# Softmax attention on one core: value matmuls of 32 columns, and an unread score matmul where no maximum is left to run ahead

## The chip, the cores and the metric

The kernel runs on one core of one Trainium2 chip. The time is the device time of one execution in microseconds (us); lower is better. The kernel before took 3046.71 us (median of 3 runs, 3046.7 to 3048.19). Its engines, by the names of the profile: PE is the matrix engine (PEld its weight loads), DVE the vector engine, ACT the scalar engine, POOL the general one, SP the engine that issues most DMAs.

## The reference

The program is a network of two transformer layers over 8 sequences of 512 tokens with 128 channels. Each of the two layers begins with a full softmax attention of 16 heads of 8 dimensions, and it is this part that the change touches. Cut to what matters:

```python
# layer 0; layer 1 differs in how q and k are normalised, not in the attention itself
attn = jnp.einsum('bhqd,bhkd->bhqk', q, k) * scale      # B, 16 heads, 512 x 512
attn = jax.nn.softmax(attn, axis=-1)
out = jnp.einsum('bhqk,bhkd->bhqd', attn, v)
out = jnp.transpose(out, (0, 2, 1, 3)).reshape(B, N, C)
...
x = x + ga * (out @ w_proj + b_proj)                    # b_proj in layer 0 alone
```

What follows in layer 0 is a mixture of 8 experts, and in layer 1 a local attention with its feed-forward part, twice. All of it is float32.

## The kernel before, in words

A loop runs four times; each turn handles two sequences ("slots"). A turn is: attention(0), the experts, attention(1), two local layers. So there are eight passes through `attention` in a run, and each is built alike.

In `attention(l)` the work is cut into 8 groups n (two slots by four groups of 4 heads) and each group into 4 tiles t of 128 tokens, 32 blocks (n, t) in all. In a block PE does three kinds of matmul:

- `score_for_max` (L868): queries of a tile against all 512 keys of one head, 48 rows of the array, 128 columns, bf16, into one of banks 0 to 2. DVE takes the row maximum from it (L1585). Four to a block.
- `score_minus_max` (L881): the same product transposed, keys of a tile against all 512 queries, 51 rows: three rows more bring in minus the maximum. Into bank 3, 4 or 6; ACT takes the exponential of it (L1248). Four to a block.
- `weigh_values` (L897): the four heads' values and a column of ones, 128 rows by 16 columns each, float32, against the exponentials of the block before. The four go to four strips of 32 partitions of bank 5, of which 16 are written; the profile shows each as two matmuls. ACT copies the bank out once in four blocks (L1264).

The operands of the two kinds of score lie in two halves of the rows of the array: a head's `half` is `hh // 2`. `TURN = (2, 3, 0, 1)` makes `score_minus_max` take the halves in the other order than `score_for_max`, so that the neighbours in the program always lie on different halves.

The maxima run ahead of their use: block (n, t) computes the maximum for the block 7 further on (`AHEAD` is 28 scores). So in the last 7 of the 32 blocks of each pass nothing is left for `score_for_max`, and these blocks hold the scores minus maximum, the value matmuls and the small "steps" of other work (L804 and the like) that the tables of `schedule()` put at fixed places. PE works through its instructions in the order in which they are written. `step("m", ...)` turns the maxima of the next group into rows, once per group.

Of the kernel before, what the change touches and what calls it, by code (L numbers as in the profile page):

```python
# [26 lines left out]
H, DH = 16, 8  # L27
GRP = 4
# [222 lines left out]
def adaln_kernel(nc, x, consts, sel, ones, att_w, moe_w, ffn_w, vec, cT, wmod, out):  # L251
    ctx = ExitStack()
    with ctx:
# [11 lines left out]
        bank = [banks[:, i, :] for i in range(8)]  # L265
# [65 lines left out]
        vaug = [part(NT * H * 16).rearrange("p (t h c) -> p t h c", t=NT, h=H) for u in range(SLOTS)]  # L331
# [219 lines left out]
        NU = SLOTS * NG  # L551
# [24 lines left out]
        def a_count(l, n, s):  # L576

            return l * (NU * 16 - AHEAD) + n * 16 + s

        def ahead_of(n, t):  # L580

            return divmod(NT * n + t + AHEAD // GRP, NT)

        def program(turn, only_head):
# [25 lines left out]
            with nc.Block() as block:  # L610
# [102 lines left out]
                def _(pe):  # L713
                    mm = nc.tensor.matmul
# [12 lines left out]
                    def score_operands(n, s):  # L727

                        t, hh = divmod(s, GRP)
                        half, pair = divmod(hh, 2)  # L730
                        rows_q = slice(HALF * half, HALF * half + KR)
                        return qst[rows_q, n, pair, t * 128:(t + 1) * 128], kst[rows_q, n, pair, :]
# [127 lines left out]
                    def attention(l):  # L860

                        def score_for_max(n, s):
                            i = a_count(l, n, s)
                            if s == 0:
                                stack_loaded(l, n)
                            if i >= 3:
                                pe.wait_ge(a_mx, i - 2)
                            mm(bank[i % 3][:, :], *score_operands(n, s), start=True, stop=True).then_inc(a_mm, 1)  # L868

                        def score_minus_max(n, t, k):  # L870

                            half, pair = divmod(TURN[k], 2)
                            v = l * NU * 16 + n * 16 + t * GRP + k
                            if n == 0 and t == 0 and k == 0:
                                pe.wait_ge(ones_rd, 32 * (l + 1))
                            if t == 0 and k == 0:
                                pe.wait_ge(m_row, 48 * (l * NU + n + 1))
                            if v >= 3:
                                pe.wait_ge(e_done, v - 2)
                            rows_k = slice(HALF * half, HALF * half + MR)  # L880
                            mm(bank[(3, 4, 6)[v % 3]][:, :], kst[rows_k, n, pair, t * 128:(t + 1) * 128],  # L881
                               qst[rows_k, n, pair, :], start=True, stop=True).then_inc(s_mm, 1)

                        def weigh_values(n, t):

                            u, g = divmod(n, NG)
                            v = n * 16 + t * GRP
                            pe.wait_ge(e_done, l * NU * 16 + v + GRP)
                            if t == 0:
                                if l or u:  # L890
                                    read(pe, "v", l, u)
                                if n == 0:
                                    pe.wait_ge(o_clear, l + 1)
                                else:
                                    pe.wait_ge(o_raw, l * NU + n)
                            for k, hh in enumerate(TURN):
                                r = mm(bank[5][32 * hh:32 * hh + 16, :], vaug[u][:, t, GRP * g + hh, :],  # L897
                                       pt[(v + k) % PTB], start=(t == 0), stop=(t == NT - 1))
                            r.then_inc(pv_done, 1)

# [14 lines left out]
                        for n in range(NU):  # L915
                            for t in range(NT):
                                later, i = ahead_of(n, t)
                                for k in range(GRP):
                                    if later < NU and k < 2:
                                        score_for_max(later, i * GRP + k)  # L920
                                    score_minus_max(n, t, k)
                                    if later < NU and k >= 2:
                                        score_for_max(later, i * GRP + k)
                                    if k == 1:
                                        for st in att_steps[l].get((n, t), [])[0:1]:
                                            step(*st)
                                if t == 1 and n + 1 < NU:
                                    step("m", l, n + 1)
                                if t:
                                    weigh_values(n, t - 1)  # L930
                                elif n:
                                    weigh_values(n - 1, NT - 1)
                                for st in att_steps[l].get((n, t), [])[1:]:
                                    step(*st)
# [1026 lines left out]
```

## Time and profile before

| | us |
|---|---|
| median of 3 runs | 3046.71 (3046.7 to 3048.19) |
| the profiled execution, its own time | 3064.91 |
| its span, first to last instruction | 3063.3 |
| mean granted clock of PE over the span | 0.850 of full speed |
| PE busy | 2454.2 (80%) |
| DVE busy | 1711.7 (56%) |
| ACT busy | 1704.0 (56%) |

The granted clock of PE has two levels in the trace: 1.00 is 2.4 GHz and 0.50 is 1.2 GHz; the number of a stretch is the mean over it. The page's rows of busy tenths show one digit for each of 40 equal slices of the span:

```profile
PE 2454.2 (80%) x13102; PEld 1190.2 (39%) x13102; DVE 1711.7 (56%) x3825; ACT 1704.0 (56%) x3827; POOL 540.9 (18%) x699
...
PEld 1226422535323732253522462235452255224444
DVE  2753574655384457556447436564736734747473
ACT  0464366766455436666726544676753643667564
```

No engine is busy all the time: PE is the busiest, and the other two wait for it by turns.

### The profile page before, as it was taken

What the parts mean: (1) busy time and instruction counts of PE and PEld (TensorE: products, weight loads), DVE (VectorE), ACT (ScalarE), POOL (GpSimd) and SP (SyncE); (2) the same over time, 40 slices, a digit from 0 to 9 for tenths busy, and PEclk for the clock granted to TensorE, in tenths of its full rate; (3) what the DMA queues carried; (4) which work ended last, traced back from release to release, by engine and by line L of the source; (5) the groups of instructions that cost most, each with busy time, mean ns of one, the idle gap of its engine ahead of it and who ended that gap; (6) DMA issues with size and microseconds to landing.
All of it is one profiled execution on the core that took longest, in us unless ns stands there. A gap on an engine that the chain in (4) does not pass through costs nothing. (4 is left out here: it accounts for less than half of the span.)

```text
span 3063.3 us, 40221 instructions
## 1 busy us (share of the span) xinstructions
PE 2454.2 (80%) x13102; PEld 1190.2 (39%) x13102; DVE 1711.7 (56%) x3825; ACT 1704.0 (56%) x3827; POOL 540.9 (18%) x699
## 2 busy tenths in 40 slices
PE   2789887877688988787868898878776898887777
PEld 1226422535323732253522462235452255224444
DVE  2753574655384457556447436564736734747473
ACT  0464366766455436666726544676753643667564
POOL 0112102121021211303002121130301122012210
PEclk9779778898888968889878896889887888779898
DMA  4201210000110121000011021000002012100000
GB/s 195 70 25 41 63 43 1 1 1 4 54 43 21 47 57 43 1 1 1 5 54 43 28 80 43 17 1 1 1 8 78 16 57 66 37 6 1 1 1 31
DMA packets 95302, 98.43 MB, mean 32 GB/s; under 512 B 12864, under 2 KB 79680, under 8 KB 94656
## 3 DMA queue, kind: packets, MB, share of 16 engines
q1 hardware_dynamic: 90992, 87.32, 9.2%
q0 software_dynamic: 4096, 8.40, 1.0%
q8 instruction: 118, 1.93, 0.3%
q14 instruction: 96, 0.79, 0.1%
HBM read 52.03 MB, written 42.86 MB: 31 GB/s over the span
## 5 line engine op out<-in xcount | busy, mean ns | idle before, releaser
L1248 ACT ACTIVATE stage_memory<-banks 128x512 f32<-128x512 f32 x1024 | 540.9, 599 | 309.4 <-PE banks L881 307.6
L1585 DVE TENSOR_REDUCE mx<-banks 128x1 f32<-128x512 f32 x912 | 570.1, 682 | 169.3 <-PE banks L868 167.8
L881 PE MATMUL banks<-stage_memory 51*128 51x512 bf16 x1024 | 369.1, 453 | 43.1 <-ACT stage_memory L1248 43.0
L897 PE MATMUL banks<-stage_memory 128*16 128x512 f32 x2048 | 326.9, 717 | 80.0 <-ACT stage_memory L1264 79.8
L868 PE MATMUL banks<-stage_memory 48*128 48x512 bf16 x912 | 344.1, 460 | 32.9 <-DVE mx L1585 15.4
L1351 ACT ACTIVATE stage_memory<-banks,lm,nrm 128x192 f32<-128x192 f32 (+1 forms) x512 | 248.8, 512 | 0.2
L1752 POOL TENSOR_TENSOR rs<-ve,mhalf 128x4 f32<-128x4 f32 x49 | 49.7, 1017 | 991.3 <-DVE ve L1424 986.6
L1778 POOL TENSOR_TENSOR stage_memory<-stage_memory,tab 128x512 f32<-128x512 f32 x128 | 162.7, 1272 | 349.6 <-ACT stage_memory L1309 325.6
L1696 DVE TENSOR_REDUCE lm<-banks 128x4 f32<-128x768 f32 (+1 forms) x128 | 112.5, 879 | 149.5 <-PE banks L1078 149.0
L868 PEld LDWEIGHTS banks<-stage_memory 48*128 48x128 bf16 x912 | 67.1, 98 | 302.8 <-DVE mx L1585 175.4
L1620 DVE TENSOR_TENSOR stage_memory<-stage_memory,banks 128x352 f32<-128x352 f32 (+1 forms) x144 | 78.9, 548 | 161.9 <-PE banks L961 61.8
L881 PEld LDWEIGHTS banks<-stage_memory 51*128 51x128 bf16 x1024 | 70.1, 98 | 221.4 <-ACT stage_memory L1248 156.4
L1047 PE MATMUL banks<-fw,SH 128*128 128x512 f32 x256 | 138.3, 623 | 20.8 <-DVE SH L1577 17.7
L1652 DVE TENSOR_TENSOR stage_memory<-banks,tab 128x512 f32<-128x512 f32 x128 | 85.0, 664 | 110.8 <-ACT stage_memory L1309 110.6
L1761 POOL CAST m<-mneg 16x128 bf16<-16x128 f32 x64 | 17.9, 279 | 727.8 <-issue 454.4
L848 PE MATMUL banks<-G,fw 128*128 128x512 f32 (+1 forms) x192 | 113.1, 689 | 28.5 <-DVE stage_memory L1510 13.5
L1078 PE MATMUL banks<-stage_memory 64*128 64x192 f32 (+1 forms) x1024 | 133.0, 387 | 0.0
L1113 PE MATMUL banks<-stage_memory 128*64 128x128 f32 x1024 | 100.5, 296 | 40.2 <-ACT stage_memory L1334 30.8
L1332 ACT ACTIVATE stage_memory<-banks 128x256 f32<-128x256 f32 x96 | 36.8, 384 | 169.6 <-PE banks L1096 166.9
L1274 ACT ACTIVATE stage_memory<-banks 128x352 f32<-128x352 f32 (+1 forms) x144 | 69.7, 484 | 107.7 <-PE banks L959 87.0
L1309 ACT ACTIVATE stage_memory<-banks 128x512 f32<-128x512 f32 x128 | 76.2, 595 | 92.7 <-PE banks L1047 92.2
L1709 DVE TENSOR_SCALAR stage_memory<-stage_memory,lrec 128x192 f32<-128x192 f32 (+1 forms) x512 | 124.8, 308 | 4.5
(228 smaller groups left out, 4787.5 us busy)
## 6 DMA issues: line engine op xcount, KB each, us to landing
stage_memory<-scr_parts SPq DMA_DIRECT2D x256, 96.0 KB, 2.6
scr_parts<-stage_memory SPq DMA_DIRECT2D x34, 384.0 KB, 2.6
scr_parts<-stage_memory SPq DMA_DIRECT2D x34, 256.0 KB, 2.9
stage_memory<-scr_x SPq DMA_DIRECT2D x24, 256.0 KB, 3.3
mw<-in_moe_w SPq DMA_DIRECT2D x1, 4900.0 KB, 21.7
scr_parts<-stage_memory SPq DMA_DIRECT2D x34, 128.0 KB, 2.8
scr_y<-stage_memory SPq DMA_DIRECT2D x8, 448.0 KB, 3.0
fw<-in_ffn_w SPq DMA_DIRECT2D x1, 3114.0 KB, 27.5
```

The source lines that it names most:

```text
L848: r = mm(o[0:GC[c], :], FW("w1", d)[:, w:w + GC[c]], G[u][:, :], start=True, stop=True)
L868: mm(bank[i % 3][:, :], *score_operands(n, s), start=True, stop=True).then_inc(a_mm, 1)
L881: mm(bank[(3, 4, 6)[v % 3]][:, :], kst[rows_k, n, pair, t * 128:(t + 1) * 128], qst[rows_k, n, pair, :], start=True, stop=True).then_inc(s ...
L897: r = mm(bank[5][32 * hh:32 * hh + 16, :], vaug[u][:, t, GRP * g + hh, :], pt[(v + k) % PTB], start=(t == 0), stop=(t == NT - 1))
L1047: mm(bank[m % 16 % 3][:, :], SH[u][:, t * 128:(t + 1) * 128], FW(n, d), start=True, stop=True).then_inc(f_main, 1)
L1078: r = mm(bank[2 * (w % 2) + par][:, j * 192 + lo:j * 192 + 192], qk[u][p:p + 64, f, t * 128:(t + 1) * 128], qk[u][p:p + 64, 4 + f, t * 128 ...
L1248: fn(pt[v % PTB], bank[(3, 4, 6)[v % 3]][:, :], ACT.Exp, scale=float(DH) ** -0.5) \
L1351: fn(pr[w % 3][:, par, j, 64 + lo:256], bank[2 * (w % 2) + par][:, j * 192 + lo:j * 192 + 192], ACT.Exp, scale=nrm[:, u, 1, t, h:h + 1], b ...
L1585: nc.vector.tensor_reduce(mx[n % 2][:, c:c + 1], bank[i % 3][:, :], axis=AX.X, op=ALU.max).then_inc(a_mx, 1)
L1696: link(nc.vector.tensor_reduce(lm[w % 3][:, :, :], s[:, :, :, lo:192], axis=AX.X, op=ALU.max))
L1709: r = ts(p, p, lrec[w % 3][:, par, j:j + 1], None, ALU.mult)
L1778: tt(heads(xt[m % 2]), heads(raw2[m % 2]), tab[:, d, 2 * (n == "k"), t, :].unsqueeze(1).to_broadcast([128, LH, LD]), ALU.mult) \
```

## The change

Two edits, both in the PE program of `attention`; no other engine's instructions change.

First, a value matmul takes 32 columns of the values instead of 16: its own head's 16 and the 16 that lie behind them in memory, which are the next head's. It writes all 32 partitions of its strip of bank 5; the second 16 are not used by what follows. The last head, whose neighbour would lie behind the end, keeps 16. So 15 of 16 value matmuls are wider.

Second, in the 7 blocks of a pass in which `ahead_of` gives a group past the last one, a matmul `unread_score` stands at each place at which `score_for_max` would stand. It is the score product of the block itself, 48 rows by 128 columns by 512, on the other half of the rows than the `score_minus_max` beside it. It writes bank 0 or 1, updates no semaphore, and nobody reads it. Ahead of the first of them PE waits until DVE has taken all maxima of the pass, since banks 0 and 1 are then free. That makes 28 of them in a pass and 224 in a run.

```diff
--- before.py
+++ after.py
@@ -867,6 +867,9 @@
                                 pe.wait_ge(a_mx, i - 2)
                             mm(bank[i % 3][:, :], *score_operands(n, s), start=True, stop=True).then_inc(a_mm, 1)
 
+                        def unread_score(n, s):
+                            mm(bank[s % GRP // 2][:, :], *score_operands(n, s), start=True, stop=True)
+
                         def score_minus_max(n, t, k):
 
                             half, pair = divmod(TURN[k], 2)
@@ -881,6 +884,10 @@
                             mm(bank[(3, 4, 6)[v % 3]][:, :], kst[rows_k, n, pair, t * 128:(t + 1) * 128],
                                qst[rows_k, n, pair, :], start=True, stop=True).then_inc(s_mm, 1)
 
+                        def rows_of(head):
+
+                            return 16 if head == H - 1 else 32
+
                         def weigh_values(n, t):
 
                             u, g = divmod(n, NG)
@@ -894,7 +901,9 @@
                                 else:
                                     pe.wait_ge(o_raw, l * NU + n)
                             for k, hh in enumerate(TURN):
-                                r = mm(bank[5][32 * hh:32 * hh + 16, :], vaug[u][:, t, GRP * g + hh, :],
+                                head = GRP * g + hh
+                                m, a = rows_of(head), (t * H + head) * 16
+                                r = mm(bank[5][32 * hh:32 * hh + m, :], vaug[u].rearrange("p t h c -> p (t h c)")[:, a:a + m],
                                        pt[(v + k) % PTB], start=(t == 0), stop=(t == NT - 1))
                             r.then_inc(pv_done, 1)
 
@@ -915,12 +924,17 @@
                         for n in range(NU):
                             for t in range(NT):
                                 later, i = ahead_of(n, t)
+                                beside = score_for_max
+                                if later >= NU:
+                                    if (later, i) == (NU, 0):
+                                        pe.wait_ge(a_mx, a_count(l, NU, 0))
+                                    later, i, beside = n, t, unread_score
                                 for k in range(GRP):
-                                    if later < NU and k < 2:
-                                        score_for_max(later, i * GRP + k)
+                                    if k < 2:
+                                        beside(later, i * GRP + k)
                                     score_minus_max(n, t, k)
-                                    if later < NU and k >= 2:
-                                        score_for_max(later, i * GRP + k)
+                                    if k >= 2:
+                                        beside(later, i * GRP + k)
                                     if k == 1:
                                         for st in att_steps[l].get((n, t), [])[0:1]:
                                             step(*st)
```

How the order moves on PE, at two places. The first is the beginning of the first block without maxima, (6, 1) of attention(0). L881 of before is L884 of after, L897 is L906, and L871 is the unread score. Before:

```order
L897 MATMUL banks<-stage_memory 16x512 [waits e_done]
L897 MATMUL banks<-stage_memory 16x512 x3
L881 MATMUL banks<-stage_memory 128x512 [waits e_done] x2
L816 MATMUL banks<-mw,H0 128x8 [waits ln_h,step_read1]
L816 MATMUL banks<-mw,H0 128x8 x3
L881 MATMUL banks<-stage_memory 128x512 [waits e_done] x2
```

After:

```order
L906 MATMUL banks<-stage_memory 32x512 [waits e_done]
L906 MATMUL banks<-stage_memory 32x512 x3
L871 MATMUL banks<-stage_memory 128x512 [waits a_mx]
L884 MATMUL banks<-stage_memory 128x512 [waits e_done]
L871 MATMUL banks<-stage_memory 128x512
L884 MATMUL banks<-stage_memory 128x512 [waits e_done]
L816 MATMUL banks<-mw,H0 128x8 [waits ln_h,step_read1]
L816 MATMUL banks<-mw,H0 128x8 x3
L884 MATMUL banks<-stage_memory 128x512 [waits e_done]
L871 MATMUL banks<-stage_memory 128x512
L884 MATMUL banks<-stage_memory 128x512 [waits e_done]
L871 MATMUL banks<-stage_memory 128x512
```

The rows after the values show one new wait, for `a_mx`, on the first unread score, and then one unread score beside each score minus maximum; the step with the gate's product (L816) stays in the middle of the block.

The second place is two blocks without any step, (6, 3) into (7, 0) and (7, 1). Before:

```order
L897 MATMUL banks<-stage_memory 16x512 [waits e_done]
L897 MATMUL banks<-stage_memory 16x512 x3
L881 MATMUL banks<-stage_memory 128x512 [waits e_done,m_row]
L881 MATMUL banks<-stage_memory 128x512 [waits e_done] x3
L897 MATMUL banks<-stage_memory 16x512 [waits e_done]
L897 MATMUL banks<-stage_memory 16x512 x3
L881 MATMUL banks<-stage_memory 128x512 [waits e_done] x4
```

After:

```order
L906 MATMUL banks<-stage_memory 32x512 [waits e_done]
L906 MATMUL banks<-stage_memory 32x512 x3
L871 MATMUL banks<-stage_memory 128x512
L884 MATMUL banks<-stage_memory 128x512 [waits e_done,m_row]
L871 MATMUL banks<-stage_memory 128x512
L884 MATMUL banks<-stage_memory 128x512 [waits e_done] x2
L871 MATMUL banks<-stage_memory 128x512
L884 MATMUL banks<-stage_memory 128x512 [waits e_done]
L871 MATMUL banks<-stage_memory 128x512
L906 MATMUL banks<-stage_memory 32x512 [waits e_done]
L906 MATMUL banks<-stage_memory 32x512 x3
```

The unread scores carry no wait. In each block the first two stand ahead of their neighbour and the last two behind it, so the last one stands between the block's last score and the value matmuls (L906, 32 columns instead of 16).

## Rows read from the trace of the kernel before

**Rows 1.** The page: its first line, and the granted clock in 40 slices.
```profile
span 3063.3 us, 40221 instructions
...
PEclk9779778898888968889878896889887888779898
```

**Rows 2.** Busy time by stretch: the stretches without maxima; PEclk is the granted clock.
```profile
core 0: us, PE busy (x) PEld busy (x) DVE busy (x) ACT busy (x) POOL busy (x), PEclk, DMA share, GB/s
198.00:232.80 34.80, 30.91 (x131) 6.42 (x129) 9.25 (x46) 17.58 (x35) 9.33 (x12) 0.59 0.15 44
946.40:973.80 27.40, 22.52 (x129) 6.15 (x129) 9.21 (x46) 17.42 (x35) 9.21 (x12) 0.88 0.06 20
2433.70:2467.90 34.20, 30.30 (x129) 6.31 (x129) 9.20 (x46) 17.53 (x35) 9.21 (x12) 0.60 0.15 45
481.00:507.70 26.70, 21.34 (x110) 4.37 (x104) 3.08 (x9) 16.59 (x33) 1.40 (x4) 0.81 0.00 1
1223.00:1255.60 32.60, 28.09 (x110) 4.62 (x110) 3.11 (x9) 16.63 (x33) 1.39 (x4) 0.58 0.00 1
1972.80:1999.70 26.90, 21.54 (x110) 4.43 (x111) 3.11 (x9) 16.64 (x33) 1.39 (x4) 0.81 0.01 1
```

**Rows 3.** The same view: the stretches of attention ahead of those, with maxima.
```profile
855.70:946.40 90.70, 78.23 (x450) 21.64 (x454) 69.84 (x120) 58.60 (x116) 16.82 (x33) 0.87 0.11 36
2347.60:2433.70 86.10, 73.59 (x450) 20.54 (x454) 69.58 (x120) 58.50 (x116) 16.81 (x33) 0.92 0.12 38
382.00:481.00 99.00, 84.81 (x464) 25.25 (x467) 72.39 (x127) 64.83 (x125) 9.36 (x25) 0.78 0.10 33
1126.40:1223.00 96.60, 81.87 (x464) 24.73 (x467) 72.10 (x127) 64.78 (x125) 9.35 (x25) 0.81 0.11 34
```

**Rows 4.** The same view: two stretches at half clock in the first attention.
```profile
187.20:197.40 10.20, 10.20 (x44) 2.84 (x43) 6.42 (x11) 5.38 (x10) 1.01 (x1) 0.50 0.01 1
204.20:232.80 28.60, 26.37 (x100) 4.65 (x98) 5.06 (x25) 13.73 (x26) 7.93 (x8) 0.50 0.18 54
```

**Rows 5.** Timeline, PE ahead of the second: start us, us, instruction [idle before].
```profile
203.00 1.05 PE L897 MATMUL banks<-stage_memory 128*16 128x512 f32 x8 [1.66 <-ACT stage_memory L1264]
```

**Rows 6.** Timeline of a block at full clock.
```profile
961.04 0.60 PE L881 MATMUL banks<-stage_memory 51*128 51x512 bf16 x3
...
961.47 2.06 ACT L1248 ACTIVATE stage_memory<-banks 128x512 f32<-128x512 f32 x4 [0.31 <-PE banks L881]
...
962.12 0.39 PE L881 MATMUL banks<-stage_memory 51*128 51x512 bf16 x1 [0.47 <-ACT stage_memory L1248]
...
962.44 1.05 PE L897 MATMUL banks<-stage_memory 128*16 128x512 f32 x8
...
963.42 0.60 PE L881 MATMUL banks<-stage_memory 51*128 51x512 bf16 x3
```

**Rows 7.** Timeline of another such block, at half clock.
```profile
1232.84 1.03 PE L881 MATMUL banks<-stage_memory 51*128 51x512 bf16 x3
...
1234.66 1.91 PE L897 MATMUL banks<-stage_memory 128*16 128x512 f32 x8
...
1236.50 1.03 PE L881 MATMUL banks<-stage_memory 51*128 51x512 bf16 x3
```

**Rows 8.** Timeline: a score with and a score without the maximum, together.
```profile
884.00 0.39 PE L868 MATMUL banks<-stage_memory 48*128 48x512 bf16 x1
884.00 0.39 PE L881 MATMUL banks<-stage_memory 51*128 51x512 bf16 x1
```

**Rows 9.** Timeline: the last two maxima, and the first block without any.
```profile
1972.79 1.28 DVE L1585 TENSOR_REDUCE mx<-banks 128x1 f32<-128x512 f32 x2
...
1973.70 0.60 PE L881 MATMUL banks<-stage_memory 51*128 51x512 bf16 x3
```

**Rows 10.** Groups by line and shape: busy us, mean ns of one, idle before.
```profile
L1113 PEld LDWEIGHTS banks<-stage_memory 128*64 128x64 f32 x1024 | 55.7, 143 | 80.8 <-ACT stage_memory L1334 56.1 <-issue 23.7
...
L897 PEld LDWEIGHTS banks<-stage_memory 128*16 128x16 f32 x2048 | 36.9, 97 | 179.1 <-ACT stage_memory L1248 117.1 <-issue 61.5
```

## The prediction

> **What bounds the kernel now.** I read the page first, then the busy time by stretch, then the timeline of single blocks, then the groups by line.
>
> The page gives a span of 3063.3 us and, in its row of the granted clock, slices from 6 to 9 tenths: PE is at half clock for a good part of the run [rows 1]. The two levels are 1.00 (2.4 GHz) and 0.50 (1.2 GHz), so a mean of 0.85 is 30% of the time at 0.50.
>
> The busy time by stretch shows where this costs most. I cut each of the eight passes of attention at the end of its last maximum; what follows are the seven blocks without maxima, called the tail here. The same tail has two lengths [rows 2]: in attention(0) 27.4 us at a granted clock of 0.88 (a second one in the third turn is like it) and 34.8 and 34.2 us at 0.59 and 0.60; in attention(1) 26.7 and 26.9 us at 0.81 and 32.6 us at 0.58 (in the second turn and, alike, in the fourth). The instructions are the same and ACT's busy time hardly moves, 17.42 against 17.58 us; PE's goes from 22.52 to 30.91 us. So half of the eight tails run nearly wholly at half clock and cost 6 to 7 us more for it.
>
> The timeline of a block without steps says how. At full clock the block takes 963.42 - 961.04 = 2.38 us: three scores start, ACT takes four exponentials in 2.06 us, the fourth score waits for the first exponential, and 1.05 us of value matmuls follow [rows 6]. At half clock it takes 1236.50 - 1232.84 = 3.66 us, with 1.91 us of value matmuls and 1.03 us in place of 0.60 for the three scores [rows 7]. PE and ACT take turns, so what PE loses is on the path: 1.28 us a block, 35% of the slow one.
>
> Ahead of the tail every score minus maximum has a score for the maximum beside it. These stretches run at 0.87 to 0.92 in attention(0) and 0.78 to 0.81 in attention(1) [rows 3] (of the four not shown, three equal one of these within 0.2 us, and the one of the first turn is 87.9 us at 0.89). They fall to half clock as well, but come back: in the first turn a stretch of 10.2 us at 0.50 ended with the pairs still running, while the next, in the tail, lasted from 204.2 us to its end, 28.6 us [rows 4]. Before it fell, PE had stood idle for 1.66 us for ACT's copy of bank 5 [rows 5]. What a pair has and a tail block has not is the second matmul, on the other half of the rows.
>
> **The change part by part.** All sums are against the profiled execution, whose own time is 3064.91 us (span 3063.3). The median of the timed runs is 3046.71, 18.2 us less; I carry a difference over as it is, scaled by 0.994, which changes nothing at this size.
>
> *224 unread scores, the clock.* They make a tail block on PE look as the blocks ahead of the tail do: each score minus maximum has a partner. I take it that the tail, too, then comes back from half clock. The four slow tails become like the quick ones: 34.8 - 27.4 = 7.4, 34.2 - 27.4 = 6.8, and twice 32.6 - 26.8 = 5.8, in all 25.8 us [rows 2]. The quick tails still hold time at half clock: a mean of 0.81 over 26.8 us is 0.38 of it, 10.2 us; 35% of that is 3.6 us. A mean of 0.88 over 27.4 us is 6.6 us, so 2.3 us. The fall behind the idle wait for ACT's copy will stay, since no matmul is added inside a wait; what can get shorter is the way back. I take a third of the 3.6 us for the four tails of attention(1), 4.8 us, and nothing for attention(0). Bounds of this second term: nothing, and all of it, 4 x 3.6 + 4 x 2.3 = 23.6 us.
>
> *224 unread scores, their own time.* A score with and one without the maximum start together and take 0.39 us each, as one alone does [rows 8, 6]. So the unread one costs nothing where it starts with its neighbour. The third score of a block loses something: before, it lay on the free half and started with the second (three in 0.60 us, two starts apart by 0.21); now it has to wait for the second unread one and starts 0.21 us later. It is hidden: its exponential is the third, and two exponentials, half of 2.06 us, lie ahead of it. The last unread score lies between the block's last score and the values, beside that score on the other half, and ends with it. I take 0. If the halves did not overlap for these, the first and the fourth score of each of 56 blocks would come 0.22 us later, 25 us in all; rows 8 speak against it, and nothing speaks for a time below nothing other than the clock.
>
> *The wait for the last maxima.* It is new, once a pass. DVE ends the last maxima at 1972.79 + 1.28 = 1974.07 us, and the first score of the tail started at 1973.70 [rows 9]; the other seven passes show the same distance. Behind the waiting matmul on PE stand the four scores and all that follows; ACT waits for the first of them. So 0.37 us on the path, eight times: 3.0 us. It could be hidden by the copy of bank 5 that PE waits for in the same block, but ACT does that copy behind these very exponentials. Bounds 0 and 3.0.
>
> *Values of 32 columns.* 960 of 1024 value matmuls are wider. The moving side stays at 512 columns, so the matmul time stays. The weight load grows. No row shows a load of 32 columns in float32; a load of 16 takes 97 ns and one of 64 takes 143 [rows 10], so by the line between them 16 more columns are 15 ns. Of a group of four only the first load is not covered by matmuls: 256 groups by 15 ns are 3.8 us. Bounds: 0, if the queue hides it, and 256 x 46 ns = 11.8 us, if 32 cost what 64 do. For the clock I give the width nothing: a value matmul fills its strip of the array and runs 1.05 us for the four as before. That can be wrong, and is the first rival.
>
> The sum: 25.8 + 4.8 - 0 - 3.0 - 3.8 = 23.8 us less, 3064.9 to 3041.1; against the median of 3046.7 that is 3023 us.
>
> **The rivals.**
>
> *The width raises the clock as well.* Then the blocks ahead of the tail gain too. At half clock they spend, by rows 3 and the first turn, 2 x (1 - clock) x length: 19 + 24 + 24 + 14 us in attention(0) and 44 + 37 + 44 + 37 us in attention(1), 243 us. If all of it went and each us gave back 35%, 85 us: about 2938 us; half of it, 2981. For it: the value matmuls are the longest PE work of a block, 1.05 of 2.38 us [rows 6], and use half of the columns of their strips. Against: the tail at full clock stays there with them as they are, and the trace has no wider ones to compare.
>
> *The clock does not follow the unread scores.* They start and end with their neighbours, so they add almost nothing to PE's busy time. Then only the costs are left: 3.0 + 3.8 = 6.8 us, 3053 us, and it is slower. It decides if the slow tails stay at 0.58 to 0.60. For it: in the slow tails PE is busy for 28.09 of 32.6 us, 86%, and in the quick ones 21.34 of 26.7, 80% [rows 2], so PE already looks busy. Against: the pairs ahead of the tail come back [rows 4].
>
> The Trainium skill ("TensorE: Matmul & The Clock Gate", section on what is actually happening) says that the gate is set by how busy the PE has been recently. Read as busy time, the rule gives this rival, since the unread scores add none; but the trace does not follow it in that reading, for the busier tails are the slow ones.
>
> *The gain is not in the timed runs, or is given back.* The profiled execution is 18.2 us longer than the median, as much as three slow tails. The timed runs may hold fewer of them, and moved by some us, the stretches ahead of the tail fall to half clock at other places: the same stretch took 90.7 and 86.1 us, and 99.0 and 96.6 [rows 3]. With 10 us to gain instead of 30, and 7 of cost, the time is 3043. For it: that difference of 18.2 us. Against: three timed runs within 1.5 us, so the clock's pattern is steady.
>
> **How the numbers follow.** The forecast has 0.62: 3023 us, its own range 3001 (all of the half clock gone, no cost of the loads: 25.8 + 23.6 - 3.0 = 46) to 3042 (second term 0, the loads 11.8, one slow tail less to win: 25.8 - 6.5 - 3.0 - 11.8 = 4.5). The width raising the clock has 0.13, the clock not following 0.09, the gain not there 0.16. A range of 2992 to 3047 holds nearly all of the first and the last and a little of the second. About 0.2%, 6 us, is what a measurement of this kernel can tell from no change: faster are the forecast but for its edge and the first rival, 0.62 + 0.13 and a little of the last, 0.77; the same, 0.14; slower, 0.09.
>
> **What would show each step.** In the profile after: the eight tails at 0.80 or more of the clock and none above 29 us (if some stay at 0.6, the second rival). A block without steps at 2.4 us with the unread scores in it; each unread score starting with its neighbour. The first of each tail waiting for DVE by some 0.4 us. The weight loads of the values near 112 ns and their groups still at 1.05 us. The stretches ahead of the tails where they were, 86 to 99 us; if they are much shorter, the first rival is right. The forecast is wrong if the tails are quick and the time is not, or the reverse.

## The result and the profile after

The kernel after takes 3029.32 us (median of 20 runs, 3010.26 to 3041.54) against 3046.7 us for the kernel before on the same chip (20 runs, 3028.25 to 3067.1). The ratio is 0.9937, 95% interval 0.9919 to 0.9956, which is 19 us less (13 to 25 by the interval). Forecast were 23.8 us less and 3023 us, with a range of 2992 to 3047: right in its sign, and 5 to 6 us too large in its size, though 23.8 lies inside the interval. Later sets of runs on other chips have medians of their own for the kernel before (3043.98, 3047.94 and 3058.22 us), so each experiment is read by its ratio. The ratio leaves out runs that are more than 1.5% above the fastest of their kernel; for e4_same_half, where these are two of four, it is visibly smaller (1.018) than the quotient of the medians (1.026).

The profiled execution after has a span of 3008.3 us and is the shortest of its 20; the one of before, 3064.91 us, is longer than all but one of the 20 runs of before. Their difference of 55 us is therefore no measure of the change, and what follows compares stages and not spans. From the page of after, its first line and its row of the granted clock (before: [rows 1]):

```profile
span 3008.3 us, 40669 instructions
...
PEclk9799779898889968989879996899987898799998
```

The busy time by stretch of after, for the tails of the first attention(0), the first attention(1), the fourth attention(0) and the fourth attention(1) (columns as in [rows 2]; the other four are 27.9, 25.0, 27.8 and 25.0 us at 0.88 and 0.93):

```profile
core 0: us, PE busy (x) PEld busy (x) DVE busy (x) ACT busy (x) POOL busy (x), PEclk, DMA share, GB/s
196.20:224.10 27.90, 23.36 (x157) 6.70 (x157) 9.21 (x46) 17.44 (x35) 9.32 (x12) 0.88 0.07 22
469.00:494.00 25.00, 20.07 (x138) 4.69 (x138) 3.09 (x9) 16.62 (x33) 1.39 (x4) 0.93 0.01 1
...
2390.40:2415.50 25.10, 20.41 (x159) 5.93 (x157) 9.25 (x46) 17.43 (x35) 9.22 (x12) 1.00 0.07 23
2667.20:2692.30 25.10, 20.17 (x140) 4.79 (x139) 3.16 (x9) 16.69 (x33) 1.39 (x4) 0.93 0.01 1
```

No tail is longer than 27.9 us or below 0.88, where before four of eight took 32.6 to 34.8 us at 0.58 to 0.60 [rows 2]. PE holds 28 matmuls more in each and is yet busy for a shorter time than in the slow tails of before (23.36 against 30.91 us in the first), because it has more clock.

The timeline of the second attention(0)'s tail in after, PE alone, its head and one block up to the next wait for the copy of bank 5 (columns as in [rows 5]):

```profile
927.96 0.39 PE L871 MATMUL banks<-stage_memory 48*128 48x512 bf16 x1 [0.34 <-DVE mx L1599]
927.97 0.39 PE L884 MATMUL banks<-stage_memory 51*128 51x512 bf16 x1
...
940.18 0.39 PE L871 MATMUL banks<-stage_memory 48*128 48x512 bf16 x1
940.18 0.39 PE L884 MATMUL banks<-stage_memory 51*128 51x512 bf16 x1
940.41 0.38 PE L871 MATMUL banks<-stage_memory 48*128 48x512 bf16 x1
940.41 0.59 PE L884 MATMUL banks<-stage_memory 51*128 51x512 bf16 x2
940.62 0.38 PE L871 MATMUL banks<-stage_memory 48*128 48x512 bf16 x1
941.26 0.39 PE L884 MATMUL banks<-stage_memory 51*128 51x512 bf16 x1 [0.26 <-ACT stage_memory L1262]
941.27 0.39 PE L871 MATMUL banks<-stage_memory 48*128 48x512 bf16 x1
941.58 1.07 PE L906 MATMUL banks<-stage_memory 128*32 128x512 f32 x8
942.58 0.39 PE L871 MATMUL banks<-stage_memory 48*128 48x512 bf16 x1
...
945.71 0.71 PE L906 MATMUL banks<-stage_memory 128*32 128x512 f32 x4 [1.66 <-ACT stage_memory L1278]
```

The first unread score (L871) of the pass waits 0.34 us for DVE; the rest start with their neighbours (L884). The block from 940.18 to 942.58 takes 2.40 us against 2.38 without unread scores [rows 6]. The wait of 1.66 us for ACT's copy stands as it stood [rows 5].

Groups by line and shape of after (columns as in [rows 10]):

```profile
L871 PE MATMUL banks<-stage_memory 48*128 48x512 bf16 x224 | 72.5, 405 | 2.7 <-DVE mx L1599 2.7
...
L906 PEld LDWEIGHTS banks<-stage_memory 128*32 128x32 f32 x1920 | 43.1, 111 | 165.1 <-ACT stage_memory L1262 114.8 <-issue 49.8
```

The eight waits at the heads of the tails are 2.7 us together, and a value load of 32 columns takes 111 ns.

### The profile page after: what moved, and what is told of

The parts are those of the page before. It is cut to its first block and busy times, and to the rows that moved or that the text cites. A ratio compares the mean times of both kernels' runs of the same rounds, so it can differ in the third digit from the quotient of the medians.

```text
span 3008.3 us, 40669 instructions
## 1 busy us (share of the span) xinstructions
PE 2400.1 (80%) x13326; PEld 1182.8 (39%) x13326; DVE 1711.6 (57%) x3825; ACT 1705.6 (57%) x3827; POOL 541.2 (18%) x699
## 5 line engine op out<-in xcount | busy, mean ns | idle before, releaser
L884 PE MATMUL banks<-stage_memory 51*128 51x512 bf16 x1024 | 354.8, 428 | 39.7 <-ACT stage_memory L1262 39.4
L906 PE MATMUL banks<-stage_memory 128*32 128x512 f32 x2048 | 308.6, 676 | 81.5 <-ACT stage_memory L1278 80.9
L884 PEld LDWEIGHTS banks<-stage_memory 51*128 51x128 bf16 x1024 | 71.5, 97 | 149.6 <-ACT stage_memory L1262 123.7
L1108 PE MATMUL banks<-cst,stage_memory 128*128 128x128 f32 x512 | 127.9, 308 | 0.0
```

The lines of the kernel that those rows point to most:

```text
L906: r = mm(bank[5][32 * hh:32 * hh + m, :], vaug[u].rearrange("p t h c -> p (t h c)")[:, a:a + m], pt[(v + k) % PTB], start=(t == 0), stop=( ...
L1108: r = nc.tensor.transpose(bank[4][:, a:a + 128], pr[w % 3][:, par, j, 128:256], ident)
```

## The experiments

In the text below, "ahead" is the stretch of a pass from its first score minus maximum to its tail, and "rest" is all that is left of the span, the first 28 scores for maxima of each attention(0) with it. The table adds up the eight tails, the eight stretches ahead and the rest in each profiled execution; it is worked out from the instructions' times in the traces. The cut between ahead and tail is where [rows 2] have it: at the start of the last two maxima, 1.28 us before the last of them ends, and not at its end. "To experts" adds up the four times from the last value matmul of attention(0) to the first matmul of the experts.

| profiled execution | span | tails | ahead | rest | to experts |
|---|---|---|---|---|---|
| before | 3063.3 | 242.6 | 746.3 | 2074.4 | 7.4 |
| before, again (e8) | 3050.8 | 237.3 | 746.9 | 2066.6 | 5.3 |
| width alone (e2) | 3042.8 | 231.5 | 754.2 | 2057.1 | 3.0 |
| after | 3008.3 | 208.7 | 743.0 | 2056.6 | 8.4 |
| unread scores alone (e1) | 3019.2 | 216.0 | 739.7 | 2063.5 | 4.3 |
| small unread scores (e3) | 3035.5 | 216.4 | 750.6 | 2068.5 | 5.8 |
| unread scores on the same half (e4) | 3133.3 | 311.2 | 755.5 | 2066.6 | 3.0 |
| tail's waits filled (e5) | 3008.6 | 189.6 | 740.7 | 2078.3 | 11.5 |
| all waits filled (e6) | 2989.9 | 190.3 | 716.4 | 2083.2 | 11.7 |
| e5 and lone scores (e7) | 3010.6 | 190.7 | 735.8 | 2084.1 | 11.7 |
| e6 and lone scores (e9) | 2988.3 | 190.1 | 726.0 | 2072.2 | 12.0 |
| e9 and those at the start (e10) | 2969.1 | 189.5 | 707.2 | 2072.4 | 12.0 |
| e6 with the width (e11) | 2989.5 | 189.8 | 722.3 | 2077.4 | 11.7 |

Each row is one execution. The stretches ahead have the same scores in the first seven rows and still spread from 739.7 to 755.5 us, so a difference of 10 us there between two rows shows nothing by itself.

### e1_unread_only: the unread scores without the width

```diff
 def rows_of(head):
-    return 16 if head == H - 1 else 32
+    return 16
```

> The unread scores stay, the value matmuls go back to 16 columns. Theory A (the unread scores alone raise the clock of the tails): all eight tails between 25 and 28 us at 0.85 or more of the clock, as in the changed kernel, loads of the values 97 ns again, stretches ahead of the tails unchanged; time 3026 us, 3 less than the changed kernel. Theory B (the width raises the clock too): some tails back at 30 us or more, the stretches ahead of them longer than in the changed kernel by 3 us or more a pass; time 3036 us or more.

Measured: 3020.83 us (7 runs, 3013.88 to 3028.98) against 3043.98 (24 runs); ratio 0.9921 (0.9892 to 0.9951), that is 24 us less. Its interval overlaps that of the changed kernel (0.9919 to 0.9956): the unread scores carry the whole gain. Two of its tails, by stretch:

```profile
197.20:226.00 28.80, 24.61 (x159) 6.72 (x157) 9.26 (x46) 17.48 (x35) 9.33 (x12) 0.82 0.10 32
470.30:495.20 24.90, 19.94 (x138) 4.51 (x139) 3.12 (x9) 16.65 (x33) 1.40 (x4) 0.93 0.01 1
```

PE is busy for 24.61 of 28.80 us, 85%, in a tail that runs at 0.82. The kernel before had 28.09 of 32.6 us, 86%, in one that ran at 0.58 [rows 2]. These are means over tails, and half a clock by itself makes PE busier. At the same half clock, the slow tail of before (first line), e1 (second) and, as a look ahead, e4 (third) have:

```profile
204.20:214.40 10.20, 10.20 (x43) 2.23 (x41) 4.51 (x23) 4.92 (x10) 0.40 (x1) 0.50 0.01 3
203.40:206.80 3.40, 3.40 (x16) 1.56 (x12) 1.54 (x9) 1.63 (x3) 0.27 (x1) 0.50 0.03 8
206.00:226.50 20.50, 20.50 (x78) 5.01 (x70) 5.14 (x27) 8.07 (x14) 5.72 (x8) 0.50 0.04 13
```

PE is busy all the time in each; e1 was back at full clock right after the stretch shown, while before stayed at half clock to the end of the tail and e4 for all of its 20.5 us. So the clock does not follow the share of the time in which PE is busy alone. What else it goes by is not shown. The Trainium skill ("TensorE: Matmul & The Clock Gate", section on what is actually happening) says that the gate goes by how busy the PE has been of late; read as busy time, it tells neither these two tails nor these three stretches apart.

### e2_wide_only: the width without the unread scores

```diff
-                                if later >= NU:
-                                    if (later, i) == (NU, 0):
-                                        pe.wait_ge(a_mx, a_count(l, NU, 0))
-                                    later, i, beside = n, t, unread_score
+                                beside = score_for_max if later < NU else (lambda *a: None)
```

> Value matmuls of 32 columns stay, the unread scores and their wait are left out. Theory A: slow tails of 32 to 35 us at about 0.6 of the clock come back in about half of the passes, loads of 111 ns; time 3050 us, the kernel before plus 4. Theory B (the width raises the clock): tails of 28 us at most and the time between the kernel before and the changed one, 3030 to 3040 us.

Measured: 3046.63 us (12 runs), ratio 1.0026 (0.9997 to 1.0054). The groups by line, and then two tails by stretch:

```profile
L906 PEld LDWEIGHTS banks<-stage_memory 128*32 128x32 f32 x1920 | 45.1, 115 | 173.5 <-ACT stage_memory L1259 119.7 <-issue 53.4
```

```profile
199.60:231.50 31.90, 27.70 (x131) 6.65 (x129) 9.25 (x46) 17.58 (x35) 9.32 (x12) 0.68 0.15 47
940.10:975.00 34.90, 31.00 (x131) 6.76 (x129) 9.25 (x46) 17.57 (x35) 9.21 (x12) 0.59 0.15 44
```

Slow tails are still there (a third one of 31.8 us is not shown). The stretches ahead add up to 754.2 us against 746: no sign that width raises the clock, and the time does not fall either, so that rival falls.

### e3_small_unread: an unread score of 33 rows and 65 columns

```diff
-mm(bank[s % GRP // 2][:, :], *score_operands(n, s), start=True, stop=True)
+rows_q = slice(HALF * half, HALF * half + 33)
+mm(bank[hh // 2][0:65, :], qst[rows_q, n, pair, t * 128:t * 128 + 65],
+   kst[rows_q, n, pair, :], start=True, stop=True)
```

> Each unread score uses 33 rows and 65 columns of the array in place of 48 and 128, with the same 512 columns moved, so it takes the same time at the same place. If only the time in which PE works counts for the clock, the tails stay at 25 to 28 us at 0.85 or more and the time is that of the changed kernel, 3029 us. If how much of the array works counts, the tails lie between: clock 0.6 to 0.8, 28 to 33 us, time 3035 to 3045 us.

Measured: 3038.65 us (10 runs), ratio 0.9989 (0.9963 to 1.0015). Two tails:

```profile
195.80:223.80 28.00, 23.49 (x157) 7.25 (x156) 9.19 (x46) 17.43 (x35) 9.32 (x12) 0.88 0.07 22
1209.00:1235.40 26.40, 21.77 (x140) 5.29 (x138) 3.14 (x9) 16.65 (x33) 1.39 (x4) 0.87 0.01 1
```

In the profile the small matmul does for the tails what the full one does (216.4 against 216.0 us), but the timed gain is 3 us and not 24, and the two intervals lie apart. Each of the two expectations holds for one half of this: the tails are as with the full matmul, the time is nearly that of before. The profiled execution, 3037.11 us, is close to the median. Its stretches ahead (750.6 against 739.7 us) and rest (2068.5 against 2063.5) are longer than in e1; both lie within what the rows above spread over. One cost shows in the groups by line: a load of 65 columns takes longer than one of 128, which takes 97 ns in e1. It is at most 224 x 18 ns = 4 us.

```profile
L874 PEld LDWEIGHTS banks<-stage_memory 33*65 33x65 bf16 x224 | 19.5, 115 | 58.5 <-issue 45.7 <-DVE mx L1603 10.0
```

Where the rest of the gain went, and how large the second matmul must be, stays open.

### e4_same_half: the unread score on the same half as its neighbour

```diff
 def unread_score(n, s):
+    s = s - s % GRP + TURN[s % GRP]
     mm(bank[s % GRP // 2][:, :], *score_operands(n, s), start=True, stop=True)
```

> Each unread score lies on the same half of the rows as the score minus maximum beside it. Theory A with overlap by halves: the unread one no longer starts with its neighbour but 0.22 us apart, the first and the fourth score of a block come 0.22 us later, a block without steps goes from 2.4 to 2.8 us, tails of 28 to 31 us at a clock as high as in the changed kernel; time 3045 us. If the halves don't matter: no change against the changed kernel, 3029 us, tails of 25 to 28 us.

Measured: 3123.56 us (4 runs, 3082.46 to 3135.12), ratio 1.0178 (1.0109 to 1.0247). The timeline of one block at full clock, PE alone:

```profile
504.84 0.39 PE L872 MATMUL banks<-stage_memory 48*128 48x512 bf16 x1
504.96 0.48 PE L885 MATMUL banks<-stage_memory 51*128 51x512 bf16 x2
505.19 0.48 PE L872 MATMUL banks<-stage_memory 48*128 48x512 bf16 x2
...
506.67 1.07 PE L907 MATMUL banks<-stage_memory 128*32 128x512 f32 x8
507.67 0.39 PE L872 MATMUL banks<-stage_memory 48*128 48x512 bf16 x1
```

and two tails:

```profile
199.70:242.80 43.10, 39.77 (x159) 10.19 (x157) 9.23 (x46) 18.59 (x35) 9.32 (x12) 0.61 0.12 36
489.80:519.40 29.60, 25.47 (x140) 6.47 (x139) 3.13 (x9) 16.97 (x33) 1.39 (x4) 0.88 0.01 1
```

At full clock the block takes 2.83 us (504.84 to 507.67) in place of 2.40, so the work does not overlap and the unread scores cost their own time. What was not foreseen is the clock: seven of the eight tails take 34.0 to 43.8 us, with 0.61 in the first. The profiled execution is the longest of the four (3135.12 us), so an ordinary one may have fewer such tails; but the shortest of the four, 3082.46 us, is still longer than each of the 24 runs of before beside it (3071.51 us at most). The same unread matmuls, one after another instead of at the same time, did not bring this tail back from half clock, and at half clock they themselves take longer.

### e8_before_again: a second profiled execution of the kernel before

> The kernel before, profiled a second time. If the first profile was an ordinary one, again about four tails of 32 us or more at about 0.6 of the clock, 240 us for the eight together. If its 18 us over the median came from tails, two slow ones or fewer and some 225 us.

Measured: 3052.39 us. Its first tail, its third and its last, by stretch:

```profile
196.30:232.10 35.80, 31.90 (x129) 6.57 (x128) 9.18 (x46) 17.52 (x35) 9.33 (x12) 0.55 0.14 43
...
944.80:979.60 34.80, 30.86 (x129) 6.36 (x128) 9.20 (x46) 17.52 (x35) 9.23 (x12) 0.59 0.15 44
...
2709.70:2734.10 24.40, 18.72 (x112) 3.99 (x110) 3.16 (x9) 16.69 (x33) 1.40 (x4) 0.93 0.01 2
```

This execution has three slow tails (the one not shown took 34.2 us) where the first had four, and not all at the same places; the fourth attention(1) went from 32.6 to 24.4 us. Which tails are slow changes from execution to execution. The tails differ by 5.3 us between the two executions and the rest by 7.8: the 12.5 us between their spans do not come from slow tails alone. Of the two expectations, 240 and 225 us for the eight tails, 237.3 is nearer to the first.

### e5_fill_tail: work in the tail's waits too

From e1. In a block of the tail with a copy of bank 5, six more unread scores stand ahead of the waiting value matmul; the wait at the head is spread over the first two banks.

```diff
+def fill_tail(n, t):
+    for r in range(6):
+        unread_score(n, t * GRP + 2 * (1 - r % 2) + r // 2 % 2)
...
+if t == 1 and ahead_of(n, t)[0] >= NU:
+    fill_tail(n, t)
```

> Values of 16 columns; the unread scores go to the bank of the three that DVE has left first, so that PE waits only for that one and not for the last maximum; and in the two places of each tail where PE waits for ACT's copy of bank 5, six more unread scores stand ahead of the waiting value matmuls. Theory A: the waits of 0.34 us for DVE are gone (2.7 us in a run), the clock no longer falls behind the copies, all tails at 0.95 or more of the clock and 24 to 25 us, 195 us together; time 3015 to 3022 us. If the fall behind the copy has another cause, or the six take longer than the wait, the tails stay at 25 to 29 us and the time at that of the unread scores alone, 3021 us or more.

Measured: 3012.25 us (6 runs), ratio 0.9894 (0.9865 to 0.9922), 32 us less. By stretch, two tails and the stretch ahead of the second:

```profile
199.60:224.10 24.50, 21.54 (x169) 6.03 (x166) 9.18 (x46) 17.35 (x35) 9.33 (x12) 1.00 0.07 23
472.90:495.80 22.90, 19.70 (x150) 4.56 (x148) 3.10 (x9) 16.61 (x33) 1.40 (x4) 1.00 0.01 2
376.60:472.90 96.30, 81.72 (x464) 24.07 (x467) 72.12 (x127) 64.75 (x125) 9.35 (x25) 0.81 0.11 34
```

All eight tails are at 1.00, 24.5 and 22.9 us, and none of the unread scores waits for DVE any more. The clock fell behind the waits for ACT's copy before, and does not fall with matmuls in them. The time is 3 us below the range that was expected. Still, against e1 the tails lose 26.4 us and the time only about 8. The timeline of e5 at the end of the first attention(0), PE alone, shows one reason:

```profile
221.89 2.20 PE L917 MATMUL banks<-stage_memory 128*16 128x512 f32 x16
227.01 1.09 PE L833 MATMUL banks<-cst,stage_memory 128*128 128x128 f32 x4 [2.92 <-DMA stage_memory<-scr_x]
```

The experts' first matmul waits for rows that a DMA brings in. A tail that ends earlier waits longer for them: 2.8 to 2.9 us here in each turn, 0.76 in two turns of e1 and 1.3 and 1.5 in the others; 11.5 against 4.3 us in all. After such an idle time the experts start at half clock, 1.09 us for four matmuls that take 0.63 in after, where the wait was shorter. The timeline of after at the same place:

```profile
225.49 0.63 PE L833 MATMUL banks<-cst,stage_memory 128*128 128x128 f32 x4 [1.41 <-DMA stage_memory<-scr_x]
```

### e6_fill_all: the waits ahead of the tails too

From e5. In the blocks ahead of the tails, three unread copies of the next score for the maximum stand ahead of each value matmul that waits for the copy of bank 5.

```diff
+def fill_ahead(n, i):
+    v = a_count(l, n, i * GRP)
+    pe.wait_ge(a_mx, v - 2)
+    for r in range(3):
+        mm(bank[v % 3][:, :], *score_operands(n, i * GRP), start=True, stop=True)
```

> As the one with filled waits in the tails, and ahead of the tails, too, three unread copies of the next score for a maximum ahead of each value matmul that waits for the copy of bank 5. If the stretches ahead of the tails fall to half clock at these waits, their clock rises from 0.78 to 0.92 to over 0.9 and they get shorter by 2 to 5 us each; time 3000 us. If PE's wait for the bank costs more than it brings, they get longer; time 3030 us.

Measured: 2992.52 us (6 runs), ratio 0.981 (0.9786 to 0.9835), 20 us below e5. The stretch ahead of the first attention(1)'s tail:

```profile
374.80:467.70 92.90, 82.74 (x479) 24.73 (x482) 71.77 (x126) 64.84 (x125) 9.39 (x25) 0.85 0.11 36
```

It took 99.0 us at 0.78 before [rows 3] and 96.3 in e5. The eight stretches ahead add up to 716.4 us against 740.7, about 3 us each, as expected. The clock did not come to the 0.9 that was expected: the four of attention(1) are at 0.85 to 0.88.

### e7_fill_tail_a and e9_fill_all_a: the lone scores of the experts' end

At the end of the experts, score matmuls of attention(1) stand alone among the experts' work (L792). e7 is e5 with three unread scores at each of them: one of the other half ahead of it, and behind it a copy of itself and another one of the other half. e9 is e6 with the same edit.

```diff
-r = mm(o[:, :], *score_operands(n, s), start=True, stop=True)
+for k in range(3):
+    if k == 1:
+        mm(o[:, :], *score_operands(n, s), start=True, stop=True).then_inc(step_mm, 1)
+    t, hh = divmod(s, GRP)
+    other = t * GRP + (hh + 2 * (k != 1)) % GRP
+    mm(bank[other % GRP // 2][:, :], *score_operands(n, other), start=True, stop=True)
```

> As the one with filled waits in the tails, and each of the 28 scores for maxima that stand alone at the end of the experts has three unread ones beside and behind it, on both halves of the rows. If their want of a partner keeps the clock at half there and into attention(1), that stretch of about 40 us at 0.5 in each turn shrinks and a turn gets 3 to 8 us shorter; time 3000 us. If DVE's maxima bound it, only PE's busy time grows and the time stays, or is 5 us longer a turn while the clock is at half.

> The filled waits in all blocks (2992.5 us) and the three unread scores at each lone score at the end of the experts (3001.8 us without the fill ahead of the tails) together. If the two gains are of different places and add up: 2992.5 - (3012.3 - 3001.8) = 2982 us. If what the one gives, the other gave already, 2992 us.

Measured: e7 3001.78 us (6 runs, 2975.73 to 3012.26), ratio 0.9821 (0.9785 to 0.9858), 11 us below e5, though with a wide spread; e9 2969.47 us (5 runs, 2958.43 to 2989.95), ratio 0.9713 (0.9683 to 0.9744). A turn gets 2.6 us shorter in e7, a little under the 3 to 8 expected. Against e6 the ratio of e9 is 0.0097 lower, where e7 against e5 has 0.0073: the two gains add up, within the intervals. From 330 to 385 us, which holds these scores, the busy time by stretch in e5 and in e7:

```profile
330.00:385.00 55.00, 43.53 (x113) 17.88 (x112) 28.96 (x46) 13.21 (x21) 11.26 (x15) 0.58 0.28 70
```

```profile
330.00:385.00 55.00, 47.03 (x220) 17.60 (x218) 31.54 (x50) 15.11 (x25) 11.85 (x17) 0.75 0.28 71
```

PE does 107 matmuls more and gets further: ACT has exponentials behind it that it had not reached before. So a third stage answers to the same cure; the edit adds a copy on the score's own half too, and which of the three unread scores is needed was not tried. The table does not show the gain of e7, whose profiled execution (3012.26 us) is the longest of its six.

### e10_fill_all_start: the lone scores at the start as well

From e9. The 28 scores that each attention(0) computes before its first block have no partner either; each gets three unread ones, into banks 6 and 3.

```diff
+alone = l == 0 and i < AHEAD
...
+if alone:
+    other = t * GRP + (hh + 2 * (k != 1)) % GRP
+    mm(bank[(6, 3)[other % GRP // 2]][:, :], *score_operands(n, other), start=True, stop=True)
```

> As the one before, and the 28 scores for maxima that stand alone at the start of attention(0) in each turn get three unread ones each as well, in banks 3 and 6. The clock is at half there for 37 to 41 us a turn. If PE at half clock is on the path there, a turn gets 2 to 5 us shorter: 2970 us. If DVE's maxima (28 by 0.69 us) bound it, no change: 2982 us.

Measured: 2966.31 us (5 runs, 2963.57 to 2970.78), ratio 0.9706 (0.968 to 0.9732). Its page:

```profile
span 2969.1 us, 42445 instructions
...
PEclk9899989898899989989889997999988999899898
```

The stretch of the first 28 maxima of the first turn, in e9 and then in e10:

```profile
89.00:109.50 20.50, 17.37 (x43) 5.15 (x42) 16.89 (x29) 2.17 (x4) 3.51 (x7) 0.50 0.08 18
88.60:110.10 21.50, 19.94 (x127) 6.71 (x123) 17.30 (x29) 2.17 (x4) 3.51 (x7) 0.84 0.11 21
```

The clock there rose from 0.50 to 0.84, and the stretch got 1 us longer and not shorter: here a faster PE buys nothing, and DVE is busy for 16.89 of the 20.5 us. That is the second expectation, no change. The time is 3 us below e9 in the median, which is not told apart from none, but its five runs lie within 7 us where e9's lie within 32. It is the best version that was run, 2.9% below the kernel before and clearly below the kernel after.

### e11_fill_all_wide: the width once more, with the waits filled

From e6, with values of 32 columns.

```diff
 def rows_of(head):
-    return 16
+    return 16 if head == H - 1 else 32
```

> The filled waits in all blocks, with value matmuls of 32 columns instead of 16. Theory A (the width does nothing for the clock and costs 14 ns at a group's first load): 2992.5 + 3.6 = 2996 us, the clock by stretch the same within 0.02. Theory B (the width raises the clock): the stretches ahead of the tails at 0.95 or more and 3 us shorter each, 2970 us.

Measured: 2989.86 us (5 runs), ratio 0.9781 (0.9754 to 0.9809); e6 had 0.981 (0.9786 to 0.9835) in another set. The difference of 0.3% is inside the intervals. The eight stretches ahead run at 0.79 to 0.95 of the clock, where e6 has 0.85 to 0.95, and add up to 722.3 against 716.4 us. They are not within 0.02 of each other one by one, as the first theory had it, but their mean clock is no higher (0.88 against 0.885) and their sum no shorter, against the second. The width can be left out.

## Why the prediction was right, point by point

**Slow tails become quick (25.8 us) and the way back is shorter (4.8 us).** The mechanism is the one forecast: e1 has it alone, e2 without it has none. In the three profiled executions without unread scores the tails add up to 242.6, 237.3 and 231.5 us, mean 237.1; in after and e1, to 208.7 and 216.0, mean 212.4. The difference is 24.8 us; the sum had 30.6 less 3.0 for the waits, 27.6. If something was mis-sized, it is the first term: it counted the four slow tails of an execution that, with 3064.91 us, was among the longest, while the second execution of before and that of e2 had three each. The last rival had named that ("The timed runs may hold fewer of them"), and this part of it has something in it. That one slow tail fewer, some 6 to 7 us, is the whole of the miss is not shown: the profiles of before are two, and a gain of 23.8 us lies inside the measured interval. The tails' lengths are read rightly; the cut, which the prediction puts at the end of the last maximum, lies 1.28 us ahead of it in every pass, which changes no difference.

**The second term.** Attention(1)'s tails went from 26.7 and 26.9 us at 0.81 to 25.0 at 0.93. That is 1.8 us each where 1.2 was taken. The fall behind ACT's copy stayed, as the working said, and e5 showed what lay in it: another 2.1 us in each of these tails and 3.4 in attention(0)'s.

**The unread scores' own time, 0.** Held: 2.40 against 2.38 us for a block, and each starts with its neighbour. e4 shows that the halves are why: 2.83 us on the same half.

**The wait for the last maxima, 3.0 us.** 2.7 measured, at 0.34 us each, in after; 4.0 in e1.

**Values of 32 columns, 3.8 us.** The load takes 111 ns in after and 115 in e2, where 112 was taken by a line between 97 and 143 [rows 10]; a group of values takes 1.07 us for 1.05. In the time, e2's ratio of 1.0026 is +8 us with an interval of -1 to +16, which holds the 3.8 but does not prove it; e11 shows no loss.

**Stretches ahead of the tails, unchanged.** 743.0 against 746.3 us, inside the spread of the table. Held, so the first rival fell here too.

**The clock doesn't follow the unread scores.** Fell with e1: no tail of after or e1 is below 0.82. The argument made against busy time, that PE is busier in the long tails, was weak, since half a clock itself makes PE busier; the stretches at equal clock under e1 are the better one.

**Given back.** What a quicker tail of attention(0) can lose is a wait for the experts' rows, which the prediction did not name. The trace of before already had it: behind the two tails of 27.4 us in attention(0) PE waited 2.9 and 3.0 us, behind those of 34.8 and 34.2 us 0.8, so that one at half clock cost about 5 us in all and not the 7 that the first term takes. Between before and after it hardly counts all the same: 7.4 us for the four turns against 8.4. It counts in e5, where 7.2 of the 26.4 us that the tails gained over e1 turned into this wait. The rest of what e5 gave back lies outside attention as well (the rest is 2078.3 against 2063.5 us) and was not traced further.

## What to carry to other kernels

Where short matmuls on part of the array alternate with waits for other engines, read the granted clock by stretch and compare stretches with the same instructions. If one of them has two lengths, it is worth a try to put an unread matmul on the idle half of the rows beside each one, and a few ahead of each wait: here this added work and still shortened the run by 2.9% in all. In this kernel they had to overlap with their neighbours: on the same half they cost their own time and the clock as well. Where another engine sets the pace, as DVE does in the first 28 maxima, a higher clock gave no time. And a gain read from one profiled execution should be sized by several of before, since here the number of slow stretches changed from one execution to the next.

## What the runs showed of the hardware that was not expected

- The clock fell behind PE's waits of 1.66 us for ACT's copy, in before and, with unread scores around them, in after; with six unread scores in each of these waits all tails of e5 are at 1.00.
- A half clock with PE busy all the time did not end within 10.2 us in before, nor within 20.5 us in e4.
- The same unread matmuls on the neighbour's half of the rows, so not at the same time, left seven of eight tails at 34 to 44 us in the profiled execution, the longest of four: in the first, PE was busy for 39.77 of 43.1 us, 92%, at a clock of 0.61.
- Executions of one kernel differ by 1.3% (3028.25 to 3067.1 us for before, 20 runs). With waits filled it was 0.3% in e6_fill_all (6 runs) and 0.2% in e10_fill_all_start (5 runs), but 1.1% in e9_fill_all_a (5 runs).
